# First edge stage of a four-layer GNN kernel: loads and gathers by group of edges in a ring, steps that find their buffer in a list, one product of 320 columns

**Trace summary.** The page is one execution under the profiler, slowest core; times in us unless marked ns, Lnnn a source line. Parts: engine busy times, 40 slices in busy tenths (PEclk is TensorE's granted clock), DMA queues, the critical chain, the costliest instruction groups (busy, mean ns, idle before and its releaser), DMA issues. The chain is left out here.

```text
span 7356.5 us, 107864 instructions
## 1 busy us (share of the span) xinstructions
PE 5136.9 (70%) x18711; PEld 3368.8 (46%) x18712; DVE 4453.0 (61%) x9899; ACT 2409.4 (33%) x6344; POOL 3534.2 (48%) x3439
## 2 busy tenths in 40 slices
PE   6876866665554777776876665857664668888864
PEld 4764755554332222222465543424442445555553
DVE  5563532222225999996616665539996548888834
ACT  1321310000112888884426663211000123333320
POOL 0027747777772555555517772027770035555500
PEclk9999998887767999997978887878997879999965
DMA  0211334442002666664418885238883212222200
GB/s 28 82 60 38 83 101 129 129 129 63 24 24 74 169 171 170 171 169 119 113 43 140 138 141 98 67 89 245 244 239 85 54 51 73 72 72 73 71 16 18
DMA packets 680073, 749.38 MB, mean 102 GB/s; under 512 B 346927, under 2 KB 498280, under 8 KB 679761
## 3 DMA queue, kind: packets, MB, share of 16 engines
q0 software_dynamic: 180544, 463.47, 25.4%
q1 hardware_dynamic: 499477, 285.38, 14.6%
HBM read 649.08 MB, written 95.24 MB: 101 GB/s over the span
## 5 line engine op out<-in xcount | busy, mean ns | idle before, releaser
L814 POOL DMA_INDIRECT a_rows<-source,a_pair x1476 | 1504.0, 1019 | 804.8 <-issue 335.8
L839 PE MATMUL a_sums<-a_rows,ident 128*128 128x256 f32 (+1 forms) x2832 | 1035.7, 512 | 52.1 <-DVE a_rows L939 49.7
L831 PE MATMUL a_near<-own,a_hot_t 128*128 x726 | 341.4, 555 | 711.8 <-DVE a_hot_t L887 711.3
L839 PEld LDWEIGHTS a_sums<-a_rows,ident 128*128 128x128 f32 x2832 | 606.6, 221 | 471.0 <-issue 163.9
L1682 POOL DMA_INDIRECT e_rows<-table_up,e_idx x532 | 579.3, 1089 | 472.0 <-DMA e_rbf<-in_rbf_t 327.5
L869 ACT ACTIVATE a_rows<-a_rows,a_power 128x128 f32<-128x128 f32 (+1 forms) x2420 | 785.2, 409 | 7.9
L895 DVE TENSOR_TENSOR a_mixed<-a_rows,a_near 128x1024 f32<-128x1024 f32 (+1 forms) x360 | 568.4, 1579 | 198.4 <-DMA a_rows<-source,a_pair 180.8
L352 POOL DMA_INDIRECT e_rows<-in_x,e_idx x532 | 518.5, 975 | 161.9 <-issue 152.5
L657 POOL DMA_INDIRECT by_dst_slots<-by_dst_pairs,by_dst_place x440 | 467.6, 1063 | 153.0 <-issue 139.8
L831 PEld LDWEIGHTS a_near<-own,a_hot_t 128*128 128x128 f32 x726 | 121.2, 207 | 912.9 <-issue 910.9
L366 PE MATMUL e_sums<-e_rows,e_hot 128*128 128x256 f32 x1056 | 361.0, 502 | 242.9 <-DMA e_rows<-in_x,e_idx 222.1
(11 more groups left out here) (509 smaller groups left out, 10563.5 us busy)
## 6 DMA issues: line engine op xcount, KB each, us to landing
a1v_part<-parts SPq DMA_DIRECT2D x125, 256.0 KB, 2.7
parts<-a_part SPq DMA_DIRECT2D x120, 256.0 KB, 2.4
parts<-a_part SPq DMA_DIRECT2D x234, 128.0 KB, 3.7
sd_key_r<-by_dst_key_cols SPq DMA_DIRECT2D x110, 256.0 KB, 3.1
sr_key_r<-by_row_key_cols SPq DMA_DIRECT2D x104, 256.0 KB
a_rows<-source,a_pair POOLq DMA_INDIRECT x1476, 4.8
e_attr<-in_ea SPq DMA_DIRECT2D x133, 128.0 KB
a_near_r<-by_dst_near_f SPq DMA_DIRECT2D x252, 64.0 KB, 5.1
```

Source lines behind the costliest of these rows:

```text
L814: pool.indirect_dma_start(out=rows[b][:, j, :], out_offset=None, in_=table, in_offset=bass.IndirectOffsetOnAxis(ap=pair[b][:, j, 1:2], axi ...
L831: nc.tensor.matmul(near[b % 2][:, 0:W], hot_t[b % 2][:, 0, :], own[:, bass.ds(w, 1), :].rearrange("p a c -> p (a c)"), start=True, stop=False)
L839: nc.tensor.matmul(sums[b % 2][:, 0:W], m.ident[:, :], rows[b][:, j, V0:V0 + W], start=(j == 0), stop=(j == J - 1)).then_inc(pe_s.sem, 1)
```

**Old kernel.**

| what | value |
|---|---|
| median of 3 runs | 7352.24 us (7350.9 to 7373.84) |
| profiled execution, its own time | 7358.37 us |
| its span | 7356.5 us |
| granted TensorE clock, mean of the span | 0.854 |
| busy: PE / PEld / DVE / ACT / POOL | 5136.9 / 3368.8 / 4453.0 / 2409.4 / 3534.2 us |
| first and last gather of the stage start at | 1036.8 and 1716.1 us |
| first product of the stage, last addition to `agg` | 1043.3 and 1716.7 us |

**Reference program.**

```python
def _L0_gnn_ref(nodes, edges, senders, receivers, W_message, ...):
    sender_features = nodes[senders]                        # 53125 x 256
    msg_in = jnp.concatenate([sender_features, edges], axis=-1)   # 53125 x 320
    messages = msg_in @ W_message
    agg = jax.ops.segment_sum(messages, receivers, num_segments=total_nodes)
    h = _layer_norm(jax.nn.relu(agg) + nodes, ln_aggr_scale, ln_aggr_bias)
...
x = _layernorm(x + _L0_gnn_ref(x, edge_attr_64, src, dst, ...))
x = _layernorm(x + _L1_gnn_ref(...)); x = _layernorm(x + _L2_gnn_ref(...)); x = _layernorm(x + _L3_gnn_ref(...))
```

**Patch.** The loads and gathers of the stage are counted by groups instead of steps. ScalarE loads sender numbers and attributes of group g once into buffer g mod 4; the attributes go into columns 256 to 319 of the same tile as the gathered rows, so that one product of 320 columns takes both. GpSimd gathers each of the 104 groups once, and raises `ready` for group g once its gathers have landed, which it looks at after it has issued those of group g + 1. SyncE still loads the receivers per step. TensorE reads the step's group and buffer from lists and addresses the tile with a register. ScalarE reloads a buffer when TensorE has done the last step of the group that was in it, by a list `begins` of each group's first step. The list building gets two more VectorE instructions and two more DMAs.

```diff
--- before.py
+++ after.py
@@ -71,7 +71,7 @@
         self.key, self.other = key, other
         self.key_around = dram(name + "_key_f", (self.edges + 2,))
         self.key_f = self.key_around[1:self.edges + 1]
-        self.gk_d, self.wk_d = dram(name + "_group", (KMAX,), I32), dram(name + "_window", (KMAX,), I32)
+        self.gk_d, self.wk_d, self.bk_d = (dram(f"{name}_{n}", (KMAX,), I32) for n in ("group", "window", "buffer"))
 
 
 class Rows:
@@ -176,6 +176,7 @@
         wk = sb("st_wk", [P, KC])
         gk_i = sb("st_gk_i", [P, KC], I32)
         wk_i = sb("st_wk_i", [P, KC], I32)
+        bk_i = sb("st_bk_i", [P, KC], I32)
         last_f = sb("st_last_f", [1, 1])
         last_i = sb("st_last_i", [1, 1], I32)
         ps = ctx.enter_context(nc.psum_tensor(tag + "st_ps", [P, 512], F32))
@@ -189,13 +190,15 @@
             sp.dma_start(dst_i[:, :], o.key.rearrange("(p c) -> p c", p=P)).then_inc(loaded, 16)
             sp.wait_ge(dve_done, 1)
             sp.dma_start(o.key_f.rearrange("(p c) -> p c", p=P), dst_f[:, :]).then_inc(stored, 16)
-            sp.wait_ge(dve_done, 25)
+            sp.wait_ge(dve_done, 27)
             sp.dma_start(o.gk_d.rearrange("(p c) -> p c", p=P), gk_i[:, :]).then_inc(stored, 16)
             sp.dma_start(o.wk_d.rearrange("(p c) -> p c", p=P), wk_i[:, :]).then_inc(stored, 16)
-            sp.wait_ge(stored, 48)
+            sp.dma_start(o.bk_d.rearrange("(p c) -> p c", p=P), bk_i[:, :]).then_inc(stored, 16)
+            sp.wait_ge(stored, 64)
             sp.dma_start(o.gk[:, :], o.gk_d.rearrange("(a k) -> a k", a=1)).then_inc(listed, 16)
             sp.dma_start(o.wk[:, :], o.wk_d.rearrange("(a k) -> a k", a=1)).then_inc(listed, 16)
-            sp.wait_ge(listed, 32)
+            sp.dma_start(o.bk[:, :], o.bk_d.rearrange("(a k) -> a k", a=1)).then_inc(listed, 16)
+            sp.wait_ge(listed, 48)
 
         @block.gpsimd
         def _(pool):
@@ -244,6 +247,8 @@
             link(nc.vector.tensor_reduce(gk[:, :], le[:, :, :], AX.X, ALU.add))
             link(nc.vector.tensor_scalar(gk[:, :], gk[:, :], -1.0, None, ALU.add))
             link(nc.vector.tensor_copy(gk_i[:, :], gk[:, :]))
+            link(nc.vector.tensor_scalar(bk_i[:, :], gk_i[:, :], NB - 1, None, ALU.bitwise_and))
+            link(nc.vector.tensor_copy(o.begins[:, :], start[0:1, :]))
 
             d_b = delta_step[:, :].unsqueeze(1).broadcast_to([P, KC, NG])
             link(nc.vector.tensor_tensor(le[:, :, :], le[:, :, :], d_b, ALU.mult))
@@ -308,66 +313,93 @@
     return eng.value_load(o.gk[0:1, bass.ds(k, 1)], min_val=0, max_val=o.groups - 1)
 
 
-def edge_sums(nc, m, o, tag, table, W, total, attr=None):
+def buffer_of(eng, o, k):
+    return eng.value_load(o.bk[0:1, bass.ds(k, 1)], min_val=0, max_val=NB - 1)
+
+
+def edge_sums(nc, m, o, tag, table, W, total, attr):
 
     with ExitStack() as ctx:
-        sb = lambda n, s, d=F32: [ctx.enter_context(nc.sbuf_tensor(f"{tag}_{n}{b}", s, d)) for b in range(NB)]
+        one = lambda n, s, d=F32: ctx.enter_context(nc.sbuf_tensor(f"{tag}_{n}", s, d))
+        sb = lambda n, s, d=F32: [one(f"{n}{b}", s, d) for b in range(NB)]
         sem = lambda n: ctx.enter_context(nc.semaphore(f"{tag}_{n}"))
-        A = attr.shape[-1] if attr is not None else 0
+        A = attr.shape[-1]
         idx, key_c = sb("idx", [P, J], I32), sb("key_c", [P, J])
-        attrs = sb("attr", [P, J, A]) if A else None
-        hot, rows = sb("hot", [P, J, P]), sb("rows", [P, J, table.shape[-1]])
+        rows = one("rows", [P, NB, J, W + A])
+        hot = sb("hot", [P, J, P])
         sums = [ctx.enter_context(nc.psum_tensor(f"{tag}_sums{b}", [P, 512], F32)) for b in range(2)] * 2
-        loaded = [sem(f"loaded{b}") for b in range(NB)]
+        loaded, keyed = [sem(f"loaded{b}") for b in range(NB)], [sem(f"keyed{b}") for b in range(NB)]
         gathered = [m.dma_sem(f"{tag}_gathered{b}") for b in range(NB)]
         hots = Stages(sem("hots"), ["hot"])
         pe_s = Stages(sem("pe"), ["sum"])
         merges = Stages(sem("merges"), ["merged"])
-        zeroed = sem("zeroed")
-        loads = 2 + (attr is not None)
+        zeroed, ready = sem("zeroed"), sem("ready")
         block = ctx.enter_context(nc.Block())
 
         @block.sync
         def _(sp):
             def front(k, i, b):
                 g = group_of(sp, o, k)
+                sp.wait_ge(hots.sem, hots.at("hot", k - NB))
+                sp.dma_start(key_c[b][:, :], o.key_f[bass.ds(g * GE, GE)].rearrange("(p j) -> p j", j=J)).then_inc(keyed[b], 16)
+            drive(sp, o, front)
+
+        @block.scalar
+        def _(act):
+            def load(g, b):
                 part = bass.ds(g * GE, GE)
-
-                sp.wait_ge(pe_s.sem, pe_s.at("sum", k - NB))
-                sp.dma_start(idx[b][:, :], o.other[part].rearrange("(p j) -> p j", j=J)).then_inc(loaded[b], 16)
-                sp.dma_start(key_c[b][:, :], o.key_f[part].rearrange("(p j) -> p j", j=J)).then_inc(loaded[b], 16)
-                if A:
-                    sp.dma_start(attrs[b][:, :, :], attr[part, :].rearrange("(p j) c -> p j c", j=J)).then_inc(loaded[b], 16)
-            drive(sp, o, front)
+                act.dma_start(idx[b][:, :], o.other[part].rearrange("(p j) -> p j", j=J)).then_inc(loaded[b], 16)
+                act.dma_start(rows[:, b, :, W:W + A], attr[part, :].rearrange("(p j) c -> p j c", j=J)).then_inc(loaded[b], 16)
+
+            for b in range(NB):
+                load(b, b)
+            with act.Fori(1, NG // NB) as i:
+                for b in range(NB):
+                    begun = act.value_load(o.begins[0:1, bass.ds(NB * i + b + 1 - NB, 1)], min_val=1, max_val=KMAX - 1)
+                    act.wait_ge(pe_s.sem, begun + pe_s.start)
+                    settle(act)
+                    load(NB * i + b, b)
 
         @block.gpsimd
         def _(pool):
             nc.gpsimd.memset(total[:, :, :], 0.0).then_inc(zeroed, 1)
 
-            def front(k, i, b):
-                pool.wait_ge(loaded[b], 16 * loads * (i + 1))
-                pool.wait_ge(pe_s.sem, pe_s.at("sum", k - NB))
+            def gather(i, b):
+                pool.wait_ge(loaded[b], 32 * (i + 1))
                 settle(pool)
                 for j in range(J):
                     pool.indirect_dma_start(
-                        out=rows[b][:, j, :], out_offset=None, in_=table,
+                        out=rows[:, b, j, 0:W], out_offset=None, in_=table,
                         in_offset=bass.IndirectOffsetOnAxis(ap=idx[b][:, j:j + 1], axis=0)).then_inc(gathered[b], 16)
-            drive(pool, o, front)
+
+            def landed(i, b):
+                pool.wait_ge(gathered[b], 16 * J * (i + 1))
+                pool.sem_inc(ready, 1)
+
+            for b in range(NB):
+                gather(0, b)
+                if b:
+                    landed(0, b - 1)
+            with pool.Fori(1, NG // NB) as i:
+                for b in range(NB):
+                    gather(i, b)
+                    landed(i if b else i - 1, (b - 1) % NB)
+            landed(NG // NB - 1, NB - 1)
 
         @block.tensor
         def _(pe):
             pe.sem_inc(pe_s.sem, pe_s.start)
 
             def back(k, i, b):
+                g = group_of(pe, o, k)
+                at = buffer_of(pe, o, k)
                 pe.wait_ge(hots.sem, hots.at("hot", k))
                 pe.wait_ge(merges.sem, merges.at("merged", k - 2))
-                pe.wait_ge(gathered[b], 16 * J * (i + 1))
+                pe.wait_ge(ready, g + 1)
+                settle(pe)
                 for j in range(J):
-                    mm = nc.tensor.matmul(sums[b][:, 0:W], hot[b][:, j, :], rows[b][:, j, 0:W], start=(j == 0), stop=(j == J - 1))
-                if A:
-                    pe.wait_ge(loaded[b], 16 * loads * (i + 1))
-                    for j in range(J):
-                        mm = nc.tensor.matmul(sums[b][:, W:W + A], hot[b][:, j, :], attrs[b][:, j, :], start=(j == 0), stop=(j == J - 1))
+                    mm = nc.tensor.matmul(sums[b][:, 0:W + A], hot[b][:, j, :], rows[:, bass.ds(at, 1), j, :].rearrange("p a c -> p (a c)"),
+                                          start=(j == 0), stop=(j == J - 1))
                 mm.then_inc(pe_s.sem, 1)
             drive(pe, o, None, back)
 
@@ -379,7 +411,7 @@
 
             def front(k, i, b):
                 w = window_of(dve, o, k)
-                dve.wait_ge(loaded[b], 16 * loads * (i + 1))
+                dve.wait_ge(keyed[b], 16 * (i + 1))
                 dve.wait_ge(pe_s.sem, pe_s.at("sum", k - NB))
                 nc.vector.tensor_tensor(hot[b][:, :, :], m.numbers[:, bass.ds(w, 1), :].broadcast_to([P, J, P]),
                                         key_c[b][:, :].unsqueeze(2).broadcast_to([P, J, P]), ALU.is_equal).then_inc(hots.sem, 1)
@@ -391,7 +423,6 @@
                 a = total[:, bass.ds(w, 1), :].rearrange("p a c -> p (a c)")
                 nc.vector.tensor_tensor(a, a, sums[b][:, 0:W + A], ALU.add).then_inc(merges.sem, 1)
```

(4 more changed lines are left out.)

**Forecast.** The prediction took GpSimd's back-to-back issue of gathers to bound the stage. 148 us saved, less 20 for the ring, 5 for the end and 3 for lists, waits and signals, gave 120 us gained: 7232 us, range 7202 to 7272.

**After the run.** Change in run time: -1.8%.

The changed kernel takes 7226.44 us, the median of 4 runs (7214.15 to 7228.15), against 7351.57 us for the kernel before, timed beside it (4 runs, 7347.88 to 7373.84). The ratio is 0.9818, with a 95% interval of 0.9803 to 0.9833: 125 us faster. The profiled execution has a span of 7225.1 us; the one before had 7356.5.

A forecast was written before the change was run, and what follows sets the result against it.

The forecast's parts named there:

- What bounds the stage: Gather stage: GpSimd issues 532 gathers back to back, 680.4 us in all, 1.28 us each, while TensorE waits for rows.
- 148 us for 29 steps' worth of gathers: Gather stage: 416 gathers instead of 532 save 29 steps' worth at 5.1 us, 148 us, all on the path setting the end.
- The prediction's average of 1.28: GpSimd's time per gather before the change, busy time plus gaps: 680.4 us over 532 gathers.
- 20 us of waits in the tighter ring: Buffer reloads: groups with two steps make GpSimd wait one or two microseconds, about 20 us lost over 29 extra steps.
- that sum starts only when GpSimd has issued one more group after it: Ring of buffers: group g - 4 must be summed before buffer g reloads, and its sum waits for the next group's gathers.
- 5 us for the end of the stage: Behind the last gather: the last group's landing and its steps stand open, 5 us more than before.
- 3 us for lists, waits and signals: Gather stage: the added lists, waits and signals cost 3 us.
- The sum: Gather stage's net gain: 148 - 20 - 5 - 3 = 120 us.
- The way to a slower kernel: TensorE slow in most steps, register reads and pauses open: 5.5 us a step, 726 us, kernel about 7397 us; slower: chance 0.02.
- 1.97 and 1.00 us: TensorE's products of one step at the better pace, added to 3.0 us.

**Why the prediction was right, and where it missed.**

**The main cause.** The stage was bound by GpSimd issuing gathers of 128 rows, 532 of them, and now issues 416. From the first gather's start to the last one's end the trace shows 680.3 us before and 525.1 us after, 155.2 us less; that is where the gain comes from. Three runs tie the time to this count. With a fifth, unread gather for each group put into the changed kernel, the stage ended 131.2 us later for 104 gathers, 1.26 us each, with nothing hidden, and the program was back within 0.1% of the kernel before (ratio 0.9991). With the single product of 320 columns alone put into the old kernel the time did not move (ratio 0.9997, 0.9987 to 1.0007), although TensorE's busy time in the stage fell from 475 to 420 us. With the single product split again into one of 256 and one of 64 columns, and the gathers left once for each group, the stage ended 16 us later and the kernel kept most of its gain (ratio 0.9839 instead of 0.9818).

**What bounds the stage: right.** The prediction read it from gathers back to back, 1.28 us each, with no releaser in most of their gaps, while TensorE waited for rows.

**148 us for 29 steps' worth of gathers: right, 155.2 measured.** 116 gathers at the undisturbed pitch of 1.251 us (0.946 of work, 0.305 of gap) are 145.1 us. The rest is that fewer gathers were held up by VectorE: from first start to last they took 15.1 us more than that pitch before and 5.0 us more after. The prediction's average of 1.28 held such stretches without knowing them.

**20 us of waits in the tighter ring: wrong, about 0.4 us.** All gaps between gathers but one were the ordinary 0.30 us, and that one was 0.68. The step that failed is "that sum starts only when GpSimd has issued one more group after it". It was read from the order of the program. In the trace the signal for group 0 came at 1046.4 us, 2.9 us after the start of its last gather, when only two of the next group's four had started: the wait was reached by GpSimd's queue ahead of the engine's work. In all 103 groups that have a next one, the third of the next four had not started yet. So TensorE starts a group about 6.9 us after its first gather and ends a step 2.4 us later at the better pace; the attributes' load is issued 0.7 us behind that and lands in 2.6 us, and the buffer is ready about 13 us after the first gather, where GpSimd comes back after 20. Even two steps at the slowest pace seen, 4.63 us each, would fit (19.5 us). With each buffer reloaded one group later, so that three groups are under way and GpSimd comes back after 15 us, waits did appear: 34 us in 36 gaps. Had the products started only behind the next group's gathers, about 3 us later, all 100 groups that go into a used buffer would have waited.

**5 us for the end of the stage: too small, 12.9 us more than before.** The prediction counted one group's landing and "its steps" as if these were one or two. The sorted edges give 129 real steps: 104 groups, 24 borders between the 25 windows of nodes, and one more because the last group also holds the padding edges, which have a window of their own. The rounds come in fours, so 132 steps are done, and the three added ones belong to the last group too. So that group has five steps, 13 us of TensorE and VectorE behind the last gather, and four of the five sum only padding. Before, each of them had gathers of its own, and they hid behind GpSimd. The 29 sets of gathers that went are thus 25 second steps of groups, 3 padding steps, and the one that was gathered ahead of the loop and never summed.

**3 us for lists, waits and signals: right in size.** The first gather starts 3.0 us later, though the stage ahead of the lists was already 1.1 us late in that execution, so the lists are worth about 1.9 us.

**The sum.** For the stage the prediction gave 120 us, and the stage's end came 139.4 us earlier. For the whole program it was 131.4 us by the two profiled spans and 125 us by the medians. The code behind the stage is the same, yet took 5636.7 us in the profiled execution before, 5644.7 after, and between 5622.8 and 5635.7 in the four experiments. The 8 us that seem to be given back there are within that scatter of 22 us and have no cause shown. The forecast of 7232 us for 7226.44 is therefore nearer than its terms, and that nearness is partly luck: the ring was put 20 us too dear and the saved gathers 7 us too low, the end of the stage 8 us too cheap, which leaves the stage 19 us better than forecast, and the 14 us by which the medians give less than the stage took most of that away.

**The way to a slower kernel** was TensorE at its slow pace with register reads in the open, 5.5 us a step. The mean granted clock of the stage rose, from 0.83 to 0.90, and a step's products took 2.42 us at the better pace instead of 2.80 (the prediction added 1.97 and 1.00 us, which overlap, to 3.0). Only 32 of the 132 steps took over 3.5 us, the longest 4.63. Steps that run back to back, with their register reads and the pause, came every 2.4 us at the end of the stage (four in 9.69 us), less than half of a group's 5.0 us of gathers.

**What to carry to other kernels.**

Where one engine issues work back to back at a fixed price, the count of issues is the time: count them at the unit that the data has (a group), not the unit that the consumer has (a step). Then look at the two ends: padding and last steps that used to hide behind the bound engine stand in the open once it is done early. For a ring, take from the trace when a signal really comes; its place in the program behind an engine's gathers does not say that it comes after them.

**What the runs showed of the hardware.**

A gather that GpSimd starts while VectorE works on two operands in SBUF is held up by VectorE. In the traces of the kernel before, of the changed one, and of the changed one with the product split in two, all the gathers of 1.11 us and more (36, 12 and 52) began inside a one-hot instruction of VectorE (0.69 us, two inputs in SBUF), and each ended 0.81 to 0.84 us after that instruction's end; a gather alone takes 0.946 us. So one that began in the last 0.12 us of a one-hot lost nothing. A gather that began up to 0.09 us ahead of the one-hot, or within 0.04 us behind its start, was not delayed either (0.94 to 0.96 us). The other way round there was hardly a wait: 306 one-hots began while a gather was under way, with a median of 0.69 us and none over 0.72, and no one-hot at all took over 0.76. VectorE's additions to `agg`, with one operand in PSUM, delayed none: 160 gathers began inside one, and the longest of them took 0.96 us. The Trainium skill, page "SBUF — State Buffer", section "SBUF: two separate sides", says that VectorE with two SBUF inputs and a GpSimd operation that reads SBUF exclude each other on shared ports, and that whichever started first holds them for the whole instruction. By that rule the gather that comes second waits, the one that comes first doesn't, and VectorE would wait for the latter. The traces agree on the first two and on the additions; on the third they differ, as the 306 one-hots that came second took at most 0.72 us where 0.69 is usual, and the measurement decides. By the gathers' distance from their undisturbed pitch this was worth 10 us of the gain (15.1 - 5.0), and 12 of the 16 us by which the stage grew when the product was split again.

The second: a signal in GpSimd's queue can come ahead of gathers that stand before it in the program. The first one of the changed kernel came at 1046.4 us, 0.9 us before a gather that stands ahead of it started (1047.28), and another gather came after that one (1048.54). Of the 103 signals with gathers of a next group ahead of them in the program, every one came at least 1.7 us before the last of these gathers started.
